# First stage of an audio-tower kernel on Trainium2: the zero fill asked for earlier, both halves of the logits ahead of the tap stores, the casts of the mixed sequence beside its sum

## The chip, the cores and the metric

The kernel runs on one core of one Trainium2 chip. The metric is the device time of one execution in microseconds (us); lower is better. The kernel before took 1567.82 us, the median of 3 runs (1564.41 to 1570.62).

## The reference, cut to what matters

The input x is (4, 750, 128). It goes through five blocks, each added to the running hidden state: a token mixer with a convolution, causal attention, an arithmetic block that leaves these inputs as its layer norm gives them, attention over 7200 given keys, and a mixture of 64 experts. The change lies in the first block, before the convolution:

```python
logits = (x @ Wl.T + bl).reshape(Bq, Tq, H, K)          # H = 4 heads, K = 31 taps
logits = jnp.where(valid[None, :, None, :], logits, -jnp.inf)
w = jax.nn.softmax(logits, axis=-1)                     # 31 weights for each token and head
xg = x.reshape(Bq, Tq, H, d)[:, jnp.clip(pos, 0, Tq - 1)]
y = jnp.einsum('bthk,btkhd->bthd', w, xg).reshape(Bq, Tq, Cq)   # dynamic depthwise mix
y = y.transpose(0, 2, 1) + bias[None, :, None]
z = jax.lax.conv_general_dilated(y, Wc, (1,), 'VALID', ...)     # 128 -> 512, 31 taps
z = jax.nn.selu((z + bc[None, :, None]).transpose(0, 2, 1))
return z @ W2.T + b2
```

## The kernel before, in words

Each engine has its own program, written out by hand, and semaphores tie them together. The kernel works through 4 batches. For each, the mixer of the next batch runs beside the convolution of this one; only for batch 0 the mixer runs alone, ahead of everything, in the order of the list `MIX_ALONE`. Every engine walks that list and does its share of each step.

The steps for a batch, with k = 0 and 1 for the first and second half of its 768 padded tokens (4 windows of 96 tokens each):

- `logits`: TensorE makes the logits of 4 windows in PSUM; VectorE adds the bias (L1150) and, at the edge, the mask (L1155), takes the maximum (L1157) and subtracts it (L1158), which counts up `shifted`; ScalarE applies the exponential (L885).
- `taps`: VectorE sums, inverts and scales (L1163 to L1165), which counts up `w_ready`; ScalarE then issues the DMA that writes the half's weights into a band matrix in DRAM, `band_dram` (L889): 96 x 16 rows of 31 values, at places shifted by one from token to token. Everything else in that matrix must be zero. So at the start ScalarE asks for a zero fill of it, in two DMAs of 768 rows of 252 values each (L878), from a tile that POOL has cleared (`zero_ready`), and each tap store waits for `zero_out`.
- `band` and `apply`, for each window j = 0 to 7: SyncE loads window j of the band and a piece of x (L596, L598), for windows 0 to 3 after the first tap store has landed (`s_written[0]`), for windows 4 to 7 after the second (`s_written[1]`); TensorE transposes the band (L1613), ScalarE copies it out of PSUM (L893), TensorE multiplies (L1619), VectorE adds the bias into `ytmp` (L1171). The loads of windows 6 and 7 also wait until windows 0 and 1 have been applied.
- `split`: VectorE clears the end of `ytmp` (L1175) and sums neighbours into `xsum` (L1177, L1178); ScalarE casts three streams to 16 bits, the even and the odd half of `ytmp` and `xsum` (L900), and VectorE subtracts each cast to get its low part (L1182), which counts up `y_ready`, for which the convolution's first product on TensorE waits (L1729 to L1731).
- `high`, `low`, `sums`: the convolution's weights, 8 pieces of 1 MB (`WcT`), are split in the same way (L907, L909, L1190, L913, L1200), with POOL adding even and odd taps (L726). POOL asks for piece 0 once the first small loads are in (`mix_in`), and for pieces 1 and 2 once the second tap store has landed (L730, L735).

ScalarE's program runs in order: while it waits to issue a tap store, nothing behind it on ScalarE starts. The same holds for VectorE's waits.

Of the kernel before, what the change touches and what calls it, by code (L numbers as in the profile page):

```python
# [81 lines left out]
             + [x for j in range(NW) for x in (("band", j), ("apply", j))] + [("split", 0)])  # L82


MIX_ALONE = ([("logits", 0), ("taps", 0), ("logits", 1), ("taps", 1), ("high", 0), ("low", 0), ("band", 0)]
             + [x for j in range(NW - 1) for x in (("band", j + 1), ("apply", j))]
             + [("apply", NW - 1), ("split", 0), ("high", 1), ("low", 1), ("sums", 0), ("sums", 1)])

# [217 lines left out]
def tower(nc, d, out):  # L306
    ctx = ExitStack()
    with ctx:
# [61 lines left out]
        for n in range(2):  # L370
# [121 lines left out]


        names = """mix_in const_in ones_ready warm_done gated_ready dve_own pool_own wprod_ps wprod_sb zero_ready zero_out
            x_in shifted exp_done w_ready ysum_ready y_hi_done y_ready
            shared_full act_read dve_read wc_hi_ready wc_lo_ready wc_sum wc_sum_hi wc_ready
            prod_full prod_free zneg_ready zexp_done z_ready ones_columns
            s_full s_free t_full t_free nmax_ready norm_done var_ready rstd_ready q_hi_done q_done
# [5 lines left out]
        s = {n: sem(n) for n in names}  # L504
# [364 lines left out]
        def _(act):  # L869
# [2 lines left out]

            act.wait_ge(s["ones_ready"], 1)
            a.activation(warm[:], ones[:, 0:1], ACT.Exp).then_inc(s["warm_done"], 1)
            act.wait_ge(s["mix_in"], MIX_IN)
            act.wait_ge(s["zero_ready"], 1)
            for n in range(2):
                act.dma_start(band_dram.rearrange("p i (a n) -> p i a n", a=2)[:, :, n],  # L878
# [3 lines left out]
            def mix(b, what, k):  # L882
                if what == "logits":
                    act.wait_ge(s["shifted"], 2 * b + k + 1)
                    a.activation(taps[k], taps[k], ACT.Exp).then_inc(s["exp_done"], 1)  # L885
                elif what == "taps":
                    act.wait_ge(s["zero_out"], 32)
                    act.wait_ge(s["w_ready"], 2 * b + k + 1)
                    act.dma_start(band_taps(GW * k), taps[k]).then_inc(s_written[k], 16)  # L889
                elif what == "band":  # L890
                    turn, bk = shared(b, what, k)
                    act.wait_ge(s["shared_full"], turn)
                    a.activation(bandT[k % 2 * (b == 0)], bank(bk, WIN)[:, 0:HEADS * WT], ACT.Copy  # L893
                                 ).then_inc(s["act_read"], 1)
                elif what == "split":

                    act.wait_ge(s["ysum_ready"], b + 1)
                    y = ytmp.rearrange("p (n two) -> p n two", two=2)
                    for n, src in enumerate((y[:, :, 0], y[:, :, 1], xsum)):
                        a.activation(ys[b % 2][n][0], src, ACT.Copy).then_inc(s["y_hi_done"], 1)  # L900

                elif what == "high":

                    e, o = taps_of(k)
                    at = 8 * (k % 2)
                    act.wait_ge(s_wc[k % 2], 16 * (k // 2 + 1))
                    a.activation(wc[0][0][:, k // 2, at:at + 8], e, ACT.Copy, scale=W_SCALE)  # L907
                    n = 8 - k % 2
                    a.activation(wc[1][0][:, k // 2, at:at + n], o[:, 0:n], ACT.Copy, scale=W_SCALE  # L909
                                 ).then_inc(s["wc_hi_ready"], 1)  # L910
                elif what == "sums":
                    act.wait_ge(s["wc_sum"], k + 1)
                    a.activation(wc[2][0][:, k // 2, 8 * (k % 2):8 * (k % 2) + 8], wc_s[k % 2], ACT.Copy, scale=W_SCALE  # L913
                                 ).then_inc(s["wc_sum_hi"], 1)
# [223 lines left out]
        def _(dve):  # L1138
# [5 lines left out]
            def mix(b, what, k):  # L1144
# [28 lines left out]
                elif what == "split":  # L1173

                    own.link(v.memset(ytmp[:, T_IN:TP], 0.0))  # L1175
                    y = ytmp.rearrange("p (n two) -> p n two", two=2)
                    own.link(v.tensor_tensor(xsum[:, 0:XP - 1], y[:, 0:XP - 1, 1], y[:, 1:XP, 0], ALU.add))  # L1177
                    own.link(v.tensor_copy(xsum[:, XP - 1:XP], y[:, XP - 1:XP, 1]))  # L1178
# [961 lines left out]
```

## Time and profile before

| | us |
|---|---|
| median of the 3 runs | 1567.82 |
| the profiled execution's own time | 1562.61 |
| its span, from the first to the last instruction | 1560.8 |
| TensorE (matmul) busy | 1471.8 |
| VectorE busy | 1027.2 |
| ScalarE busy | 722.9 |
| GpSimd (POOL) busy | 576.7 |

The profiled execution took 1.8 us more than its span, the time that lies around the instructions. Busy time is summed for each engine by itself; a matmul's span overlaps the next one's, so a busy TensorE is not one at its peak. All times below are counted from the start of the span.

### The profile page before, as it was taken

The page shows a single profiled execution, that of the slowest core. Times are in us where ns is not written, and L with a number is a line of the kernel's source. Part 1 is how long each engine was busy: PE and PEld are TensorE (multiplying, and loading weights), DVE is VectorE, ACT ScalarE, POOL GpSimd, SP SyncE. Part 2 cuts the span into 40 slices and gives each one's busy share as a digit, 9 for nine tenths or more (in the row PEclk, how much of TensorE's full clock was granted, in tenths as well). Part 3 has the DMA queues.
Part 4 walks back from the last instruction along what each step waited for, and adds up shares of the span by engine and source line. Part 5 has one row for each costly group of instructions (what it writes and reads, how often), then busy time and mean ns, then how long its engine had stood idle before and what let it go on. Part 6 is the DMA issues. An engine that isn't in the chain of part 4 may idle for free.

```text
span 1560.8 us, 30456 instructions
## 1 busy us (share of the span) xinstructions
PE 1471.8 (94%) x11724; PEld 990.5 (63%) x11724; DVE 1027.2 (66%) x1973; ACT 722.9 (46%) x1272; POOL 576.7 (37%) x632
## 2 busy tenths in 40 slices
PE   2799999999999899999999999999999999999998
PEld 2456766766666677777777777778875444444444
DVE  2754434655566667677877787755647877876766
ACT  1331222122111255566655556557665665555654
POOL 2220001001101478603460237002995564555655
PEclk9999999999999999999999999999999999999999
DMA  7441110110000278703260225000233443344543
GB/s 192 111 130 31 24 35 18 31 34 21 22 21 28 71 159 187 172 2 63 62 164 6 64 62 136 6 20 2 84 90 111 120 142 110 120 137 117 151 129 107
DMA packets 143906, 128.47 MB, mean 82 GB/s; under 512 B 86970, under 2 KB 124306, under 8 KB 142738
## 3 DMA queue, kind: packets, MB, share of 16 engines
q1 hardware_dynamic: 127186, 110.65, 27.0%
q0 software_dynamic: 2272, 12.06, 2.5%
q10 hardware_dynamic: 14304, 3.81, 1.3%
q8 instruction: 94, 1.54, 0.4%
q14 instruction: 50, 0.41, 0.1%
HBM read 106.24 MB, written 5.28 MB: 71 GB/s over the span
## 4 chain that ended last, share of the span: by engine, by line
PE 66%; POOL 11%; DVE 9%; DMA 6%; ACT 3%; issue 2%; SPq 2%; POOLq 0%; DVEq 0%; ACTq 0%
PE ps L1729 6%; PE ps L1731 5%; PE ps L1730 5%; PE ps L1995 5%; PE ps L1996 5%; PE ps L1997 5%; PE ps L1937 3%; PE ps L1931 3%; PE ps L1932 3%; DMA region_k<-region_c 3%; PE ps L1866 3%; PE ps L1901 2%; PE ps L1890 2%; PE ps L1896 2%; PE ps L1891 2%; PE ps L2007 2%
## 5 line engine op out<-in xcount | busy, mean ns | idle before, releaser
L992 ACT ACTIVATE region_c<-ps 128x720 f16<-128x720 f32 (+1 forms) x228 | 175.3, 769 | 232.8 <-PE ps L1901 232.8
L859 POOL TENSOR_TENSOR region_k<-region_c,region_k 128x480 f16<-128x480 f32 x198 | 216.8, 1096 | 164.8 <-ACT region_k L1113 164.6
L1353 DVE TENSOR_TENSOR region_c<-ps,region_c 128x720 f16<-128x720 f32 (+1 forms) x228 | 205.9, 903 | 96.8 <-ACT ps L993 94.6
L1729 PE MATMUL ps<-region_k 128*128 128x360 f16 (+1 forms) x752 | 240.7, 320 | 2.7 <-DVE region_k L1182 2.7
L1730 PE MATMUL ps<-region_k 128*128 128x360 f16 (+1 forms) x752 | 239.8, 319 | 0.0
L1731 PE MATMUL ps<-region_k 128*128 128x360 f16 (+1 forms) x752 | 239.8, 319 | 0.0
L1358 DVE TENSOR_REDUCE region_c<-ps 120x1 f32<-120x512 f32 x252 | 173.3, 688 | 75.4 <-PE ps L1866 72.9
L1931 PE MATMUL ps<-region_k,region_c 128*120 128x129 f16 (+1 forms) x1368 | 179.0, 220 | 1.9 <-ACT region_c L992 1.9
L1932 PE MATMUL ps<-region_k,region_c 128*120 128x128 f16 (+1 forms) x1368 | 178.1, 219 | 0.0
L993 ACT ACTIVATE ps<-ps 128x720 f32<-128x720 f32 (+1 forms) x228 | 174.6, 766 | 0.0
L743 POOL TENSOR_TENSOR vare<-mv,eps 120x6 f32<-120x6 f32 x20 | 3.9, 197 | 452.0 <-DVE mv L1261 452.0
L1931 PEld LDWEIGHTS ps<-region_k,region_c 128*120 128x120 f16 (+1 forms) x1368 | 162.6, 133 | 12.4 <-ACT region_c L992 2.5
L1546 DVE SCALAR_TENSOR_TENSOR ps<-ps,gates 128x480 f32<-128x480 f32 x192 | 127.9, 666 | 57.8 <-PE ps L1997 42.0
L1932 PEld LDWEIGHTS ps<-region_k,region_c 128*120 128x120 f16 (+1 forms) x1368 | 158.9, 133 | 9.8
L1107 ACT ACTIVATE region_k<-ps 128x480 f32<-128x480 f32 x198 | 111.8, 565 | 88.7 <-PE ps L1997 88.3
L1995 PE MATMUL ps<-region_b,region_k 128*128 128x480 f16 x396 | 146.2, 369 | 5.6 <-POOL region_k L855 3.4
L1113 ACT ACTIVATE region_k<-region_c 128x480 f16<-128x480 f32 x198 | 118.5, 599 | 64.8 <-DVE region_c L1552 64.4
L1996 PE MATMUL ps<-region_b,region_k 128*128 128x480 f16 x396 | 146.1, 369 | 0.0
L1997 PE MATMUL ps<-region_b,region_k 128*128 128x480 f16 x396 | 146.0, 369 | 0.0
L1890 PE MATMUL ps<-region_b,region_k 128*128 128x360 f16 (+1 forms) x456 | 141.7, 316 | 1.0 <-DVEq L1236 1.0
L1891 PE MATMUL ps<-region_b,region_k 128*128 128x360 f16 (+1 forms) x456 | 141.5, 316 | 0.0
L1552 DVE TENSOR_TENSOR region_c<-region_k,ps 128x480 f32<-128x480 f32 x192 | 125.7, 654 | 21.4 <-ACT region_k L1107 4.2
(275 smaller groups left out, 2725.0 us busy)
## 6 DMA issues: line engine op xcount, KB each, us to landing
gates<-gates_dram SPq DMA_DIRECT2D x384, 120.0 KB, 2.8
region_c<-in_k SPq DMA_DIRECT2D x56, 256.0 KB, 2.9
region_c<-in_v SPq DMA_DIRECT2D x56, 256.0 KB, 3.1
region_c<-in_WcT POOLq DMA_DIRECT2D x8, 1024.0 KB, 6.2
region_c<-in_experts SPq DMA_DIRECT2D x18, 352.0 KB, 3.0
gates<-band_dram SPq DMA_DIRECT2D x26, 189.0 KB
region_c<-in_k POOLq DMA_DIRECT2D x14, 256.0 KB, 3.0
region_k<-region_c SPq DMA_TRANSPOSE x120, 3.1
```

Source lines behind the costliest of these rows:

```text
L859: g.tensor_tensor(a_lo[u], ac[u], a_hi[u], ALU.subtract).then_inc(s["a_lo_ready"], 1)
L992: a.activation(halves(p_hi[u][0:parts]), st, ACT.Exp).then_inc(s["p_hi_ready"], 1)
L993: a.activation(st, st, ACT.Exp).then_inc(s["exp_sum"], 1)
L1353: v.tensor_tensor(halves(p_lo[u][0:parts]), two(2 * u, parts), halves(p_hi[u][0:parts]), ALU.subtract).then_inc(s["lo_ready"], 1)
L1729: mm(o, wh[:, m, j], xh[:, j:j + w], start=(j == 0), stop=False)
L1730: mm(o, wh[:, m, j], xl[:, j:j + w], start=False, stop=False)
L1731: last = mm(o, wl[:, m, j], xh[:, j:j + w], start=False, stop=(j == n - 1))
L1931: mm(sums(r), ph, vh, start=t == 0 and r % 3 == 0, stop=False, skip_group_check=True)
L1932: mm(sums(r, C), ph, vl, start=False, stop=False, skip_group_check=True)
L1995: mm(o, wh[:, bass.ds(sq * 128, 128)], xh, start=True, stop=False)
L1996: mm(o, wh[:, bass.ds(sq * 128, 128)], xl, start=False, stop=False)
L1997: last = mm(o, wl[:, bass.ds(sq * 128, 128)], xh, start=False, stop=True)
```

## The change

Three edits in the first stage. ScalarE no longer waits for `mix_in` ahead of the zero fill, only for POOL's cleared tile. In `MIX_ALONE` the step `("logits", 1)` now stands ahead of `("taps", 0)`; the later batches' list has that order already. In the step `split`, a new semaphore `y_mixed` is raised by VectorE once `ytmp` is whole; ScalarE casts the two halves of `ytmp` after that and waits for `ysum_ready` only ahead of the third cast. This third edit works in all four batches.

```diff
-MIX_ALONE = ([("logits", 0), ("taps", 0), ("logits", 1), ("taps", 1), ("high", 0), ("low", 0), ("band", 0)]
+MIX_ALONE = ([("logits", 0), ("logits", 1), ("taps", 0), ("taps", 1), ("high", 0), ("low", 0), ("band", 0)]
...
             a.activation(warm[:], ones[:, 0:1], ACT.Exp).then_inc(s["warm_done"], 1)
-            act.wait_ge(s["mix_in"], MIX_IN)
             act.wait_ge(s["zero_ready"], 1)
...
                 elif what == "split":
 
-                    act.wait_ge(s["ysum_ready"], b + 1)
+                    act.wait_ge(s["y_mixed"], b + 1)
                     y = ytmp.rearrange("p (n two) -> p n two", two=2)
                     for n, src in enumerate((y[:, :, 0], y[:, :, 1], xsum)):
+                        if n == 2:
+                            act.wait_ge(s["ysum_ready"], b + 1)
                         a.activation(ys[b % 2][n][0], src, ACT.Copy).then_inc(s["y_hi_done"], 1)
...
                     own.link(v.memset(ytmp[:, T_IN:TP], 0.0))
+                    dve.sem_inc(s["y_mixed"], 1)
                     y = ytmp.rearrange("p (n two) -> p n two", two=2)
```

On VectorE (DVE), from its first instruction on, the order before is this; `gates` holds both halves' logits and taps, `region_c` the bias, mask and sums:

```order
L1150 TENSOR_TENSOR gates<-ps,region_c 96x496 [waits shared_full,mix_in]
L1155 TENSOR_TENSOR gates<-gates,region_c 96x124 [waits dve_own]
L1157 TENSOR_REDUCE region_c<-gates 96x16 [waits dve_own]
L1158 TENSOR_TENSOR gates<-gates,region_c 96x496 [waits dve_own]
L1163 TENSOR_REDUCE region_c<-gates 96x16 [waits exp_done,shifted]
L1164 RECIPROCAL region_c<-region_c 96x16 [waits dve_own]
L1165 TENSOR_TENSOR gates<-gates,region_c 96x496 [waits dve_own]
L1150 TENSOR_TENSOR gates<-ps,region_c 96x496 [waits shared_full]
```

And this is the order of the changed kernel at the same place (its lines are numbered one higher from here on):

```order
L1151 TENSOR_TENSOR gates<-ps,region_c 96x496 [waits shared_full,mix_in]
L1156 TENSOR_TENSOR gates<-gates,region_c 96x124 [waits dve_own]
L1158 TENSOR_REDUCE region_c<-gates 96x16 [waits dve_own]
L1159 TENSOR_TENSOR gates<-gates,region_c 96x496 [waits dve_own]
L1151 TENSOR_TENSOR gates<-ps,region_c 96x496 [waits shared_full,shifted]
L1156 TENSOR_TENSOR gates<-gates,region_c 96x124 [waits dve_own]
L1158 TENSOR_REDUCE region_c<-gates 96x16 [waits dve_own]
L1159 TENSOR_TENSOR gates<-gates,region_c 96x496 [waits dve_own]
L1164 TENSOR_REDUCE region_c<-gates 96x16 [waits exp_done,shifted]
L1165 RECIPROCAL region_c<-region_c 96x16 [waits dve_own]
L1166 TENSOR_TENSOR gates<-gates,region_c 96x496 [waits dve_own]
```

The second half's four logits instructions now stand ahead of the first half's taps instead of behind them.

On ScalarE (ACT), from the warm-up exponential to the first weight cast, the order before is this:

```order
L874 ACTIVATE warm<-ones 128x1 [waits ones_ready]
L878 DMA band_dram<-gates 768x1x252 [waits zero_ready,mix_in]
L878 DMA band_dram<-gates 768x1x252
L885 ACTIVATE gates<-gates 96x496 [waits shifted]
L889 DMA band_dram<-gates 96x16x31 [waits w_ready,zero_out]
L885 ACTIVATE gates<-gates 96x496 [waits shifted]
L889 DMA band_dram<-gates 96x16x31 [waits w_ready,zero_out]
L907 ACTIVATE region_k<-region_c 128x1024 [waits wc_in0]
```

And this is the order of the changed kernel:

```order
L874 ACTIVATE warm<-ones 128x1 [waits ones_ready]
L877 DMA band_dram<-gates 768x1x252 [waits zero_ready]
L877 DMA band_dram<-gates 768x1x252
L884 ACTIVATE gates<-gates 96x496 [waits shifted] x2
L888 DMA band_dram<-gates 96x16x31 [waits w_ready,zero_out] x2
L908 ACTIVATE region_k<-region_c 128x1024 [waits wc_in0]
```

The zero fill has lost a wait, and the second exponential now stands ahead of the first tap store, so that the two tap stores follow each other.

## Rows read from the trace of the kernel before

**Rows 1.** Busy times by stage: PE, PEld, DVE, ACT, POOL, then PEclk, DMA share, GB/s

```profile
0.00:24.50 24.50, 3.62 (x16) 3.29 (x16) 8.66 (x15) 4.72 (x6) 4.63 (x14) 1.00 0.64 162
24.50:48.00 23.50, 10.96 (x97) 6.55 (x98) 5.37 (x15) 5.16 (x11) 3.44 (x3) 1.00 0.75 196
48.00:88.00 40.00, 34.06 (x194) 21.32 (x195) 34.30 (x40) 14.31 (x21) 9.61 (x6) 0.91 0.41 116
88.00:420.00 332.00, 323.10 (x2317) 217.13 (x2315) 165.31 (x418) 74.61 (x167) 29.36 (x44) 1.00 0.13 36
```

**Rows 2.** The chain that ended last, 0 to 48 us: start, us, what

```profile
3.05 2.34 DMA tokb<-in_tok_bias
...
6.12 12.09 DMA band_dram<-gates
...
18.23 6.28 DMA band_dram<-gates
...
24.89 6.00 DMA region_k<-band_dram
...
32.72 9.14 DMA region_k<-in_xw
```

**Rows 3.** Timeline, 0 to 30 us: start, us, instruction, [idle before <-releaser]

```profile
2.49 0.20 ACT L874 ACTIVATE warm<-ones 128x1 f32<-128x1 f32 x1 [0.49 <-POOL ones L713]
2.58 0.43 SPq L577 DMA_DIRECT2D ident<-in_ident  x1
...
5.41 1.38 ACTq L878 DMA_DIRECT2D band_dram<-gates  x2
...
16.13 2.33 POOL L726 TENSOR_TENSOR region_b<-region_c 128x1024 f32<-128x1024 f32 x1 [9.68 <-DMA region_c<-in_WcT]
...
21.12 0.31 ACTq L889 DMA_DIRECT2D band_dram<-gates  x1
...
29.91 0.57 POOL L730 DMA_DIRECT2D region_c<-in_WcT  x1 [11.45 <-DMA band_dram<-gates]
```

**Rows 4.** Timeline of VectorE, 4 to 20 us

```profile
7.52 0.67 DVE L1150 TENSOR_TENSOR gates<-ps,region_c 96x496 f32<-96x496 f32 x1 [7.52 <-PE ps L1610]
...
10.79 0.67 DVE L1163 TENSOR_REDUCE region_c<-gates 96x16 f32<-96x496 f32 x1 [0.76 <-ACT gates L885]
...
12.36 0.66 DVE L1150 TENSOR_TENSOR gates<-ps,region_c 96x496 f32<-96x496 f32 x1
...
14.19 0.67 DVE L1158 TENSOR_TENSOR gates<-gates,region_c 96x496 f32<-96x496 f32 x1
```

**Rows 5.** Stretches of 1 us, columns as in Rows 1

```profile
7.00:8.00 1.00, 1.00 (x6) 1.00 (x6) 0.48 (x1) 0.00 (x0) 0.00 (x0) 1.00 0.98 225
...
17.00:18.00 1.00, 0.00 (x0) 0.00 (x0) 0.00 (x0) 0.00 (x0) 1.00 (x1) 1.00 0.04 13
```

**Rows 6.** ScalarE's DMA queue, 24.5 to 26 us: packets, MB, share of 16 engines

```profile
q10 hardware_dynamic: 3, 0.00, 0.1%
```

**Rows 7.** The first four tap stores (L889, 0 to 100 us)

```profile
DMA to landing us min/median/max: 6.3/6.9/8.5
```

**Rows 8.** Timeline, 30 to 75 us

```profile
45.81 0.07 DVE L1175 MEMSET region_c<- 128x18 f32 x1 [0.18 <-DVE region_c L1171]
...
46.76 0.97 ACT L900 ACTIVATE region_k<-region_c 128x384 f16<-128x384 f32 x2 [2.12 <-DVEq L1179]
47.33 1.03 DVE L1182 TENSOR_TENSOR region_k<-region_c,region_k 128x384 f16<-128x384 f32 x2 [0.67 <-ACT region_k L900]
...
47.95 0.48 PE L1729 MATMUL ps<-region_k 128*128 128x361 f16 x1 [2.70 <-DVE region_k L1182]
...
49.96 2.23 DVE L1190 SCALAR_TENSOR_TENSOR region_k<-region_c,region_k 128x1024 f16<-128x1024 f32 x2 [1.14 <-ACT region_k L909]
...
53.48 3.18 POOL L726 TENSOR_TENSOR region_b<-region_c 128x1024 f32<-128x1024 f32 x1 [0.17 <-DVE region_k L1200]
...
54.38 4.50 DVE L1190 SCALAR_TENSOR_TENSOR region_k<-region_c,region_k 128x1024 f16<-128x1024 f32 x2
```

More of the change, by code:

```diff
@@ L494, in tower @@
         names = """mix_in const_in ones_ready warm_done gated_ready dve_own pool_own wprod_ps wprod_sb zero_ready zero_out
-            x_in shifted exp_done w_ready ysum_ready y_hi_done y_ready
+            x_in shifted exp_done w_ready y_mixed ysum_ready y_hi_done y_ready
             shared_full act_read dve_read wc_hi_ready wc_lo_ready wc_sum wc_sum_hi wc_ready
```

## The prediction, made before the changed kernel was run

> **What bounds the kernel now.** I read the busy times by stage first, then the chain of waits through the first 48 us, then the timeline around each place that the change touches.
>
> By stage [rows 1], TensorE is nearly full from 88 us on (323.10 of 332 us up to 420). Before that it isn't: 3.62 of the first 24.5 us, 10.96 of the next 23.5, and from 48 to 88 us VectorE, at 34.30 of 40, is as busy as TensorE. So the change works in the one stretch of 48 us where no compute engine is the bound. What it saves there moves the start of all later work, since nothing later waits for anything but its predecessors: every load behind it is released by a semaphore of this stage.
>
> The chain [rows 2] names what bounds those 48 us: DMAs to and from the band matrix. The zero fill is asked for at 5.41, its second half at 6.12, and lands 12.09 us later, at 18.2. The first tap store leaves at 18.23 and lands at 24.5; band loads follow, then the load of window 6 with its piece of x, asked for at 32.72 and there at 41.9; then the last windows, the split, the convolution at 47.95 [rows 8]. The tap store's weights had long been there: the first half's taps were finished on VectorE at 12.4, where L1150 of the second half follows them [rows 4]. So the first tap store waits for the zero fill alone, by 5.8 us. The second half's exponential stands behind that store on ScalarE and its taps are late for it; the second store leaves at 21.12 [rows 3].
>
> **Edit 1, the zero fill.** ScalarE is free at 2.49 + 0.20 = 2.7 [rows 3], POOL's cleared tile is older than the `ones` that released ScalarE, so the fill is asked for 5.41 - 2.7 = 2.7 us earlier. If it lands 12.1 us after its second issue as before, that is 18.2 - 2.7 = 15.5. The bounds: nothing, if the fill only gets in line with the loads of x and of the first weight piece; DMA's share is 0.98 in the stretch from 7 to 8 us [rows 5], so the engines are full there. At most 3.9 us, for then the first half's taps would bind (below). For a value near 2.7 speaks that the fill moves into a time when the engines had room (0.64 busy on average over 24.5 us [rows 1]), that its last part runs at a share of 0.04 from 17 to 18 us, behind nobody [rows 5], and that the weight piece, which competes for the same engines, still isn't asked for before the small loads have landed. I take 2.7.
>
> What it costs: the fill now runs beside the identity's and the bias's loads (issued at 2.58 and 3.05, the last landed at 5.4 [rows 2, 3]). Call their delay d. Everything on VectorE then starts d later, at 7.5 + d. I take d = 1 us, about the time of one more row of small transfers per engine, with 0 and 7 as ends (7 is the fill's whole length: 2 x 768 x 252 values of 4 bytes are 1.55 MB, at the 225 GB/s of [rows 5]).
>
> The Trainium skill ("DMA: Bandwidth & Descriptors", section "Queues, rings and completion order") says that an engine empties a whole packet of some 9 to 17 descriptors of one ring before it turns to the next, which speaks against this edit: a load of a few bytes waits for a bundle of the fill's rows at each turn. No run here shows it yet; by it d could be 2, and the sum would be 0.8 less.
>
> **Edit 2, both logits first.** On VectorE the first half's logits take 7.52 to 10.0, the second half's block from 12.36 to 14.86, 2.5 us, the taps of a half from 10.79 to 12.4, 1.65 us [rows 4]. In the new order: logits 10.1 to 12.6, taps 0 to 14.3, taps 1 to 16.0, all plus d; the exponentials lie beside the other half's work, so the 0.76 us that VectorE waited goes. The first half's taps are ready at 14.3 + d = 15.3, 2.9 us later than before, and still inside the fill's 15.5: that is the cover, and it is nearly used up. The first store leaves at about 15.5, the gain 2.7. Both stores now follow each other; the second can leave at 16.0 + d = 17.0, 4.1 us sooner than before.
>
> Does the earlier second store help? It lands at 29.6 to 29.9 before [rows 3], and the four first stores take 6.3 to 8.5 us [rows 7]; the 8.5 is this one. The first store's weights land 6.28 us after issue. Of the second store's, ScalarE's queue moved only 3 packets after 24.5 [rows 6], yet it landed 5 us later: its writes were already handed over and waited behind something. 24.5 + 5.1 = 29.6 reads like one store's writes drained behind the other's, 5.1 us each. If so, landing 1 follows landing 0 by 5 us wherever it is issued, and edit 2 gives nothing beyond edit 1. If instead each store lands a fixed time after issue, it comes at 17.0 + 6.3 to 8.5, 23.3 to 25.5, up to 4.1 us sooner and so 1.4 beyond edit 1's 2.7. I take 0.5, near the row of the 5.1 us. Behind that landing hang the loads of windows 4 to 7 and POOL's weight pieces 1 and 2, 2 MB, beside which window 6 took 9.14 us [rows 2]; they move with it.
>
> Another cost: POOL's first sum runs from 16.13 to 18.46 [rows 3], now beside the second half's taps. A VectorE pair that takes 2.23 us alone (with one of its two a little shorter) took 4.50 beside such a sum [rows 8]. So the last tap instruction may end at 18.46 + 0.67 = 19.1 instead of 17.0. Against a drain that ends at 15.5 + 11.4 = 26.9 this costs at most 19.1 + 8.5 - 26.9 = 0.7 us; I count it in the range. The Trainium skill says in "GPSIMD Engine Reference", section "Architecture", that GpSimd's read and write port is shared with VectorE; the trace agrees, 4.50 against 2.23.
>
> **Edit 3, the casts.** ScalarE starts the casts at 46.76, VectorE's clearing ended at 45.88 [rows 8]. With one semaphore step between (about 0.1 us) the first cast starts at 46.0 and ends 0.5 later; VectorE, free of the sum at 46.7, then starts L1182 at 46.75 instead of 47.33: the convolution starts 0.6 us sooner. ScalarE's third cast ends 0.75 us sooner, so the weight casts behind it and VectorE's L1190 at 49.96 move by 0.75, and that is the chain from there on. I take 0.7, bounds 0.5 and 0.8. In batches 1 to 3 the same edit takes VectorE's wait of 0.67 away, but there TensorE is full (rows 1, 88 to 420) and y is needed later: nothing, at most 3 x 0.6.
>
> **The sum.** 2.7 + 0.5 + 0.7 = 3.9 us. Against the profiled execution, 1562.6 (span 1560.8, 1.8 around it), that is 1558.7. The median of the runs shown is 5.2 above the profiled execution, so I put the changed kernel's median at 1567.8 - 3.9 = 1563.9.
>
> **The rivals.**
>
> *The fill comes no sooner.* It shares full engines with x and the weight piece, and ends with them at 18. For: the share of 0.98. Against: the idle engines at 17 us. Then only edit 3 and the second store count: 0.7 to 1.5 us, a median of 1566.7.
>
> *Stores land a fixed time after issue.* For: the middle of the first four stores is 6.9 us, so three of them took near 7 at most [rows 7]. Against: the 5 us without packets. The second landing comes 4.1 us or more sooner, band loads meet no unfinished store and may save a quarter of the 6.00 us of the chain's band load [rows 2]; gain 4.1 + 0.7 + up to 1.5, about 6 us, a median of 1561.8. The Trainium skill, same page as above, section "Anatomy of one DMA — SWDGE (gpsimd) path", treats setup and completion as one fixed cost of about 2 us; the trace doesn't agree for these stores, with 5 us after the last packets of the second one alone.
>
> *The fill holds back the small loads.* The place is ScalarE's and SyncE's queues at 3 to 5 us. If the identity, mask and bias loads wait behind the fill, logits and taps wait, and the first store with them. It turns into a loss from d = 18.2 - 14.3 = 3.9 us on. With the whole fill ahead, d = 7, the taps are there at 21.3: 3.1 us late, less the 0.7 of edit 3, so 2.4 slower, a median of 1570.2. For: all queues share the same engines. Against: the loads are issued before the fill or at the same moment, and small.
>
> *The gain is swallowed later.* From 48 to 88 us VectorE and POOL collide by chance of timing (2.3 us in [rows 8] alone) and TensorE's granted clock is 0.91 on average [rows 1]; as the parts move by different amounts (0.6, 0.75, 3.2), one collision more costs 2.3 us: a gain of 1.6, a median of 1566.2.
>
> **How the numbers follow.** The forecast, a gain of 2.5 to 5 us: 0.55. No sooner fill: 0.15. Fixed landing: 0.15. Swallowed: 0.10. Small loads held back: 0.05. All of these lie within 8 us of the start: 0.5% of 1567.8 is 7.8 us, about what a measurement of this kernel can tell from no change. Its own three runs differ by 6.2 us, so a median may be off by 3. The time goes down to 1561.8 - 3 and up to 1566.7 + 2.3: the range is 1558 to 1569. Faster by more than 0.5% needs the fixed landing and luck, or a run of luck alone: 0.12. Slower by more than that needs a fault that I don't see: 0.03. Within: 0.85.
>
> **What would show it.** The zero fill's issue at 2.7 and its landing near 15.5; the first tap store at 15.5, released by the fill (or, if d is larger than I think, by L1166 on VectorE, which is the margin of 0.2 us); the second store within 2 us of it, and its landing, read from POOL's L730, near 26.5; L1184 on VectorE straight behind the sum without an idle of 0.67; the convolution's first product near 44.2 instead of 47.95; TensorE's busy time unchanged. The prediction is wrong if the first tap store leaves after 17 or before 14.5, if the landings of the two stores are less than 3 us apart, or if the convolution starts 3 to 4 us sooner and the end doesn't.

## The result and the profile after

The changed kernel takes 1563.66 us (median of 19 runs, 1558.97 to 1568.77) against 1569.27 us of the kernel before (19 runs, 1562.83 to 1570.62). The ratio is 0.997, with a 95% interval of 0.996 to 0.998: 0.3% less, about 4.7 us, between 3 and 6. The forecast was 1563.9 us, a gain of 3.9. A second set of runs on another occasion (experiment e5 below) gave 0.9974 (0.996 to 0.9988).

The profiled execution of the changed kernel doesn't show that gain: it took 1564.24 us, 1.6 more than the one of before. So the first question is where in that execution the time went. The timeline of its first 30 us (start, us, instruction, what ended the idle time before it) answers to [rows 3]:

```profile
2.50 0.20 ACT L874 ACTIVATE warm<-ones 128x1 f32<-128x1 f32 x1 [0.49 <-POOL ones L713]
2.50 1.38 ACTq L877 DMA_DIRECT2D band_dram<-gates  x2
...
6.64 3.62 PE L1612 MATMUL ps<-region_c 128*96 128x124 f32 x16 [6.64 <-DMA tokb<-in_tok_bias]
...
14.79 0.67 DVE L1166 TENSOR_TENSOR gates<-gates,region_c 96x496 f32<-96x496 f32 x1
...
15.55 1.87 ACTq L888 DMA_DIRECT2D band_dram<-gates  x2
16.07 0.25 DVE L1165 RECIPROCAL region_c<-region_c 96x16 f32<-96x16 f32 x1
16.35 0.67 DVE L1166 TENSOR_TENSOR gates<-gates,region_c 96x496 f32<-96x496 f32 x1
16.60 2.63 POOL L726 TENSOR_TENSOR region_b<-region_c 128x1024 f32<-128x1024 f32 x1 [8.94 <-DMA region_c<-in_WcT]
...
23.51 1.72 SPq L596 DMA_DIRECT2D region_k<-band_dram  x4
...
27.70 0.58 POOL L730 DMA_DIRECT2D region_c<-in_WcT  x1 [8.47 <-DMA band_dram<-gates]
```

The fill is asked for at 2.5 instead of 5.4. The first tap store leaves at 15.55 instead of 18.23, and it leaves right behind L1166 on VectorE (14.79 + 0.67 = 15.46): the taps release it, no longer the fill. The first landing comes at 23.5 (24.5 before), the second at 27.4 to 27.7 (29.6 to 29.9). The fill's own line (L877) and that of the first four tap stores (L888, up to 100 us) show how long they took, to set beside the 12.09 us of the fill's second half in [rows 2] and beside [rows 7]:

```profile
L877 ACTq DMA_DIRECT2D band_dram<-gates x2: 665/671/677, 2.5 to 3.2; - x2
DMA to landing us min/median/max: 5.8/6.9/8.0
...
L888 ACTq DMA_DIRECT2D band_dram<-gates x4: 311/312/370, 15.5 to 73.5; - x4
DMA to landing us min/median/max: 7.2/8.1/10.3
```

The fill had landed by 3.2 + 8.0 = 11.2, four microseconds before anybody needed it. The split, from the timeline of 30 to 48 us, answers to [rows 8]:

```profile
42.78 0.07 DVE L1176 MEMSET region_c<- 128x18 f32 x1 [0.18 <-DVE region_c L1172]
42.95 0.98 ACT L901 ACTIVATE region_k<-region_c 128x384 f16<-128x384 f32 x2 [1.33 <-DVEq L1177]
43.01 0.56 DVE L1179 TENSOR_TENSOR gates<-region_c 128x383 f32<-128x383 f32 x1
...
43.90 1.03 DVE L1184 TENSOR_TENSOR region_k<-region_c,region_k 128x384 f16<-128x384 f32 x2
...
44.51 0.48 PE L1731 MATMUL ps<-region_k 128*128 128x361 f16 x1 [2.30 <-DVE region_k L1184]
...
46.18 2.23 DVE L1192 SCALAR_TENSOR_TENSOR region_k<-region_c,region_k 128x1024 f16<-128x1024 f32 x2 [0.79 <-ACT region_k L910]
```

The casts run beside the sum, VectorE goes from its sum to L1184 without the idle of 0.67, and the convolution starts at 44.51 instead of 47.95, 3.44 us sooner. VectorE's weight pair is 3.78 sooner (46.18 against 49.96).

What became of these 3.4 to 3.8 us shows in one instruction that every product has, VectorE's reading of the first partial product. These are its occurrences in the kernel before near 66, 92 and 258 us (VectorE's timeline):

```profile
66.52 0.54 DVE L1224 TENSOR_SCALAR region_c<-ps 128x361 f32<-128x361 f32 x1
...
91.87 0.54 DVE L1224 TENSOR_SCALAR region_c<-ps 128x361 f32<-128x361 f32 x1 [3.78 <-PE ps L1731]
...
257.94 0.53 DVE L1224 TENSOR_SCALAR region_c<-ps 128x361 f32<-128x361 f32 x1 [4.45 <-PE ps L1731]
```

and these the same in the changed kernel:

```profile
62.88 0.54 DVE L1226 TENSOR_SCALAR region_c<-ps 128x361 f32<-128x361 f32 x1
...
91.55 0.54 DVE L1226 TENSOR_SCALAR region_c<-ps 128x361 f32<-128x361 f32 x1 [7.25 <-PE ps L1733]
...
259.30 0.54 DVE L1226 TENSOR_SCALAR region_c<-ps 128x361 f32<-128x361 f32 x1 [6.12 <-PE ps L1733]
```

The shift is 3.64 us at 66, 0.32 at 92 and -1.36 at 258; between 92 and 226 us, and from 258 to 383, it stays the same to 0.1 us. So 3.3 us went between 66 and 92 us, 1.7 between 226 and 258. TensorE's wait from 50 to 95 us, and busy times by stretch in the changed kernel (columns as in [rows 1]), say what happened there:

```profile
PE ps L1615 <- DMA region_c<-in_xw: 4.9, 1, 4.9
...
80.00:85.00 5.00, 0.51 (x3) 0.51 (x4) 2.66 (x3) 1.83 (x2) 0.15 (x1) 0.84 0.37 93
85.00:90.00 5.00, 5.00 (x19) 2.59 (x18) 0.00 (x0) 3.22 (x4) 2.79 (x2) 0.50 0.68 225
...
226.00:258.00 32.00, 30.00 (x215) 19.97 (x213) 11.95 (x42) 8.31 (x22) 1.93 (x4) 0.95 0.06 17
```

TensorE waited 4.9 us for the next batch's first band window (L1615), and in the 5 us behind that wait its granted clock stood at 0.50, the level of 1.2 GHz: 19 matmuls instead of some 38. The kernel before has that wait too, 2.8 us, and no fall behind it. These are the first transposes behind the wait (L1613, L1615), the kernel before first, then the changed one:

```profile
87.59 0.55 PE L1613 MATMUL ps<-ident,gates 96*126 96x96 f32 x4 [2.82 <-DMA region_c<-in_xw]
...
84.49 0.90 PE L1615 MATMUL ps<-ident,gates 96*126 96x96 f32 x4 [4.89 <-DMA region_c<-in_xw]
```

From there to the mark at 92 it takes 91.87 - 87.59 = 4.28 us before, and 91.55 - 84.49 = 7.06 after. So the slower clock took 2.8 of the 3.3 us. The other 0.5 went ahead of it: the tap store of the next batch, for which this load waits, took 8.2 us (73.55 to 81.78) instead of 7.2 (77.18 to 84.43), and the load itself made up about half of that.

In the kernel before a fall of the clock lay elsewhere:

```profile
55.00:60.00 5.00, 1.88 (x13) 1.14 (x11) 4.85 (x4) 0.00 (x0) 2.23 (x2) 0.90 0.42 177
60.00:65.00 5.00, 5.00 (x20) 3.15 (x20) 4.75 (x5) 0.62 (x1) 2.36 (x2) 0.50 0.61 210
...
226.00:258.00 32.00, 30.02 (x233) 20.31 (x230) 12.31 (x43) 8.62 (x24) 1.92 (x4) 1.00 0.06 17
```

There VectorE was busy for 4.85 and 4.75 of 5 us and set the pace, so half speed on TensorE cost nothing that can be seen: from the first product to the mark at 66 it takes 18.57 us in this profile and 18.59 in experiment e12, where the clock stood at 1.00. One execution each can't tell whether the change moved the fall or chance did. The experiments had to.

### The profile page after: what moved, and what is told of

Read it like the earlier page. It is cut to its first block and busy times, and to the rows that moved or that the text cites. A ratio compares the mean times of both kernels' runs of the same rounds, so it can differ in the third digit from the quotient of the medians.

```text
span 1562.4 us, 30459 instructions
## 1 busy us (share of the span) xinstructions
PE 1474.2 (94%) x11724; PEld 990.9 (63%) x11724; DVE 1027.5 (66%) x1973; ACT 723.1 (46%) x1272; POOL 579.1 (37%) x632
```

## The experiments

Twelve further runs were made, nine of new kernels and three of kernels that had run already. Two questions led them: what each edit does to the start of the convolution, and why a start that is 3.4 us sooner isn't always seen at the end. For each kernel the start of the convolution's first product is given ("conv"), and the shift against the profile of the kernel before at 66 and at 92 us, read as above.

### e1: the zero fill alone

```diff
-            act.wait_ge(s["mix_in"], MIX_IN)
             act.wait_ge(s["zero_ready"], 1)
```

> The kernel before with only the zero fill asked for earlier. Theory (the fill is no longer what the first tap store waits for; the taps are): the fill is issued at 2.5 and lands near 11 us; the small loads land 1.2 us later than before (6.6 instead of 5.4), so the first half's taps are ready at 12.4 + 1.2 = 13.6 and the first store leaves at 13.7, the second, behind the second half's logits, at about 18.5. First landing 13.7 + 6.3 = 20.0, second 5 us or more behind it, 25 to 27. The convolution starts 2.5 to 4 us sooner than in the kernel before (47.95), near 44 to 45.5. Rival (the fill shares full engines and ends near 15.5 whatever is ahead of it): the first store leaves at 15.5.

Measured: 1560.71 us in its one run; conv 43.09, shifts -4.8 and -4.0. The fill landed at 3.2 + 8.4 = 11.6. The taps were ready at 14.21 + 0.67 = 14.9 and the first store left at 14.97, later than the 13.7 I gave, because the small loads came at 7.88 and not at 6.6. It landed 5.4 us after issue. The second left at 20.13 and took 6.7. The convolution started 0.9 us sooner than the earliest start that I gave. The theory holds in its main point: the taps release the store, and the fill is early. The delay d of the small loads isn't a constant: 1.2 us in the changed kernel, 2.5 here.

### e2: the order alone

```diff
-MIX_ALONE = ([("logits", 0), ("taps", 0), ("logits", 1), ("taps", 1), ...
+MIX_ALONE = ([("logits", 0), ("logits", 1), ("taps", 0), ("taps", 1), ...
```

> The kernel before with only both halves' logits ahead of the taps. The first store still waits for the fill, to 18.2; the second follows at about 18.7 instead of 21.1. Theory (writes of two stores drain one behind the other, and share): first landing 1 to 2 us later than before (25.5 to 26 instead of 24.5), second landing unchanged at 29.5 to 30; convolution at 48, no gain. Rival (a store lands a fixed time after issue): first landing 24.5, second near 26 to 27, convolution 2 to 3 us sooner.

Measured: 1564.0 us in its one run; conv 44.98, shifts -3.0 and -2.5. The fill landed at 17.2, and both stores left within 0.5 us. Timeline of the two stores and of the band loads that they release:

```profile
17.20 1.15 ACTq L889 DMA_DIRECT2D band_dram<-gates  x2
...
23.49 1.72 SPq L596 DMA_DIRECT2D region_k<-band_dram  x4
...
27.48 0.77 SPq L596 DMA_DIRECT2D gates<-band_dram  x2
```

The first landed after 6.3 us, the second 4.0 behind it, 9.8 after its issue at 17.67. Neither side has it all. The second landing is not where it was with an issue at 20.2 (27.9 in e3, e9 and e12), but 0.4 sooner for an issue 2.5 sooner: nearly all of the earlier issue is lost while both are under way. The first landing wasn't made later by 1 to 2 us, as I had said, but by 0.5 to 1.0 (5.3 to 5.8 in those three). The conv of 44.98 is 1.2 to 2.1 us sooner than in them (e3 without its edit, 46.18, e12 and e9), and 3 sooner than the 48 of the theory. The load of window 6 was asked for at the same time as in e9 and e12 (30.8) and came at 38.9 instead of 40.2 to 41.1; one profile can't tell whether the order did that.

### e3: the casts alone

```diff
-                    act.wait_ge(s["ysum_ready"], b + 1)
+                    act.wait_ge(s["y_mixed"], b + 1)
...
+                        if n == 2:
+                            act.wait_ge(s["ysum_ready"], b + 1)
```

> The kernel before with only the casts beside the sum. Everything up to the split at 45.8 as before; the first cast starts 0.65 us sooner, VectorE follows its sum without the idle of 0.67, the convolution's first product starts 0.6 us sooner (47.3 instead of 47.95), VectorE's next weight pair 0.75 sooner. The end moves by less than can be measured.

Measured: 1563.02 us in its one run; conv 45.77, shifts -2.4 and -2.0. The clearing of `ytmp` came at 44.04 and not at 45.81, since the fill landed at 17.3 in this execution and not at 18.2: this edit, which can't touch the first 44 us, had its clearing 1.8 us sooner, by the scatter of DMAs alone. From the clearing's start to the first product it takes 1.73 us, against 2.14 in [rows 8]: 0.41 gained, where I had forecast 0.6. The casts start 0.16 behind the clearing and the sum 0.22, side by side, as this timeline shows (columns as above):

```profile
44.04 0.07 DVE L1177 MEMSET region_c<- 128x18 f32 x1 [0.18 <-DVE region_c L1173]
44.20 0.98 ACT L902 ACTIVATE region_k<-region_c 128x384 f16<-128x384 f32 x2 [1.33 <-DVEq L1178]
44.26 0.56 DVE L1180 TENSOR_TENSOR gates<-region_c 128x383 f32<-128x383 f32 x1
```

### e4 and e8: fill and casts, the old order

```diff
-MIX_ALONE = ([("logits", 0), ("logits", 1), ("taps", 0), ("taps", 1), ...
+MIX_ALONE = ([("logits", 0), ("taps", 0), ("logits", 1), ("taps", 1), ...
```

(against the changed kernel)

> The changed kernel with the old order of logits and taps, so edits 1 and 3 without edit 2. If the two stores drain one behind the other and slow each other (first landing took 8.0 us in the changed kernel, 6.3 in the one before), edit 2 gives nothing: first store at 13.7, landing at 20.0, second store at 18.5, landing at 25 to 27, against 23.5 and 27.4 in the changed kernel; convolution at 43.5 to 44.5, within 1 us of the changed kernel's 44.5, and the same time, 0.2 to 0.4% below the kernel before. Rival (edit 2 is what brought the second store sooner): the second landing comes at 28 or later, the convolution at 45 or later.

> Edits 1 and 3 without edit 2, on the same chip as the whole change. Theory (edit 2 makes the first tap store later, by 1.9 us at 15.5 against 13.6, and the two stores slow each other): the convolution starts 1.5 to 3 us sooner than with the whole change, the time is 0.1 to 0.2% lower. Rival (the two orders are equal, the difference was one chip or one execution): convolution within 1 us, times equal.

Measured: ratios to the kernel before of 0.999 (0.9977 to 1.0003) and 0.9984 (0.9968 to 1.0); medians 1561.01 and 1561.54; conv 42.09 and 44.04; shifts -6.1 and -7.2 in the one, -4.1 and -5.4 in the other. The first store left at 13.60 and 13.99, the second at 19.92 and 19.15; landings near 19.4 and 26.5, and 19.7 and 25.5. On the chip of e8 the whole change (e5) had 1558.89 and a ratio of 0.9974 (0.996 to 0.9988), and its convolution started 0.8 us sooner than e8's, not 1.5 to 3 us later as I had expected.

So over all profiles the convolution starts no later without the new order, on average sooner, and yet the time is not lower, as I had expected of e8, but if anything higher. The same shows with the later band window of e7 and e10 below: without the new order 0.9964 (0.995 to 0.9979), with it 0.9939 (0.9923 to 0.9955), though on two chips, at starts of 44.41 and 44.56. The intervals overlap each time. What edit 2 is worth beside edit 1 stays open; the start of the convolution explains nothing of it.

### e5: the change once more

The kernel is the changed one, unaltered.

> The changed kernel once more. Theory (the gain of the first stage is carried to the end whole, and what differs between executions is when TensorE's granted clock falls): the convolution starts within 1 us of 44.5; the shift against the kernel before stays constant to 0.1 us over whole stretches and jumps only where a stretch shows a clock under 1.00. Time 0.1 to 0.4% below the kernel before. Rival (the gain is given back by one fixed cause at the load of the next batch's first band window): the shift shrinks by about 3 us at 84 us again.

Measured: 1558.89 us, ratio 0.9974 (0.996 to 0.9988); conv 43.24, shifts -4.9 and -3.3, and again 1.7 lost from 226 to 258. The shift is constant between the steps, and the clock falls at the same two places as in the first profile of the change. This is the stretch behind the band wait, then the first transpose behind the wait and the mark:

```profile
80.00:85.00 5.00, 3.54 (x14) 2.18 (x15) 2.36 (x2) 3.15 (x5) 1.41 (x2) 0.54 0.39 97
85.00:90.00 5.00, 5.00 (x33) 2.62 (x32) 1.30 (x2) 0.61 (x1) 1.52 (x1) 0.77 0.54 204
...
81.46 0.90 PE L1615 MATMUL ps<-ident,gates 96*126 96x96 f32 x4 [3.13 <-DMA region_c<-in_xw]
...
88.55 0.54 DVE L1226 TENSOR_SCALAR region_c<-ps 128x361 f32<-128x361 f32 x1 [5.54 <-PE ps L1733]
```

From the end of the wait to the mark it took 88.55 - 81.46 = 7.09 us, against 4.28 in the kernel before: the fall cost 2.8 us again. Only 1.6 were lost between the marks, because the load that ended the wait came sooner (the tap store ahead of it took 6.2 us instead of 8.2). The shift shrank at the same place again, as the rival had it.

### e6: the second store held until the first has landed

```diff
                     act.wait_ge(s["w_ready"], 2 * b + k + 1)
+                    if (b, k) == (0, 1):
+                        act.wait_ge(s_written[0], 16)
```

> The changed kernel, with the second tap store issued only when the first has landed. Theory (two stores in flight slow each other: landings of 8.0 and 10.3 us in the changed kernel): the first now lands 5.5 to 6.5 us after issue, near 21.5, the second 6.5 to 8 us after its own, near 29; the convolution starts at 45 to 46.5. Rival (the first store's 8.0 us had another cause, the pieces of x and of the weights that were still under way): the first store again takes about 8 us.

Measured: 1561.42 us in its one run; conv 45.74, shifts -2.4 and -0.8. The first store took 5.1 us, the second, issued at 21.41, 6.6 us. With the second 1.5 us behind it the first had taken 8.0 (the changed kernel), 6.9 (e5) and 6.7 (e11). The first weight piece, which was still under way, isn't the cause: in e4 and e8 the first store ran beside it for 2 us and more, and took 5.8 and 5.7. The theory holds: two stores in flight slow each other. Holding the second costs more than that, since it starts from 21.4.

### e7: fill and casts, and the next batch's first band window later

```diff
-        times = [LONG.get(x[2:], 1) for x in row]
+        times = [LONG.get(x[2:], 1) + 2 * (b == 0 and x[2:] == ("taps", 1)) for x in row]
```

(against e4)

> Edits 1 and 3 without edit 2, and the next batch's first band window two quarters of a product later in batch 0's order (a quarter is 12 matmuls, 1.8 us). TensorE waited 2.8 to 4.9 us there for the band load. Theory: the wait goes, and with it the fall of the clock behind it: 3 to 5 us under the same kernel without the later band, 0.4 to 0.7% under the kernel before. Rival (VectorE's order sets the pace of that stretch): the wait turns up at the next product and the time stays.

Measured: 1558.13 us, ratio 0.9964 (0.995 to 0.9979), 3.4 us under e8 on the same chip; conv 44.41, shifts -3.7 and -7.8. TensorE's wait for the band load is gone, the clock stands at 1.00 from 70 to 95 us, and the stretch from 66 to 92 us gives back 4.0 us where the change had lost 3.3 and 1.6.

### e9: the kernel before once more

The kernel is the one before, unaltered.

> The kernel before once more, for a second profile of it. Theory: the first tap store leaves when the zero fill lands, at 17.2 to 18.3; the convolution starts between 46.4 and 48, the scatter being that of the DMAs. Rival: 47.95 is exact, and the 46.4 that the kernel with only the casts implies (45.8 + 0.6) was that edit's doing.

Measured: 1561.49 us in its one run; conv 47.11, first store at 17.38. With e3 and e12, in which nothing ahead of the landings differs from the kernel before, the first store left at 17.3 to 17.4 in three executions of four, and 18.23 was the late one. The kernel before has its start at 46.3 to 48.0; e12's is 46.26.

### e10: the whole change and the later band window

The edit is that of e7, made in the changed kernel.

> The whole change, with the next batch's first band window two quarters later. Theory (TensorE's wait of 3.1 to 4.9 us for that load, and a fall of the clock right behind it, are what ate part of the gain): no wait there, a shift against the kernel before that grows by 3 to 4 us between 67 and 92 us; time 0.4 to 0.7% below the kernel before. Rival: the order of logits and taps matters more than this, and the time is above that of edits 1 and 3 with the later band (0.36% below).

Measured: 1554.76 us (1553.24 to 1558.02), ratio 0.9939 (0.9923 to 0.9955): 0.6% less than the kernel before, and the fastest of all. Conv 44.56, shifts -3.6 and -7.6. Stretches of its profile:

```profile
75.00:80.00 5.00, 5.00 (x34) 3.30 (x32) 4.09 (x9) 2.62 (x8) 0.00 (x0) 1.00 0.51 127
80.00:85.00 5.00, 5.00 (x37) 3.27 (x35) 3.22 (x5) 4.03 (x5) 0.13 (x1) 1.00 0.40 107
85.00:90.00 5.00, 4.66 (x36) 2.56 (x34) 5.00 (x3) 1.05 (x2) 3.32 (x2) 1.00 0.76 255
```

TensorE is full where the changed kernel had 0.51 of 5 us, at full clock. Its start at 44.56 is the same as the changed kernel's 44.51, so from there on the two profiles differ by the band window: 4.0 us gained at 92 against 3.3 lost, 7.3 in this pair. Of the 4.0, 0.6 are given back by the mark at 258 us, in e7 and e12 too, beside the 1.7 of the fall between 226 and 258 that e7 and e10 both show.

### e11: work in the wait

```diff
                 elif what == "band":
                     u, n = band_buffer(b, k)
+                    if (b, k) == (1, 0):
+                        for n_fill in range(18):
+                            mm(bank(7)[:, 0:HALF], wc[0][0][:, 0, n_fill % 8], ys[0][0][0][:, 0:HALF], start=True, stop=True)
```

(against the changed kernel)

> The whole change, with 18 matmuls of 360 columns, whose result nobody reads, in TensorE's program right ahead of its wait for the next batch's first band window; they fill the wait with work and take no more than 3 us. Theory (the clock falls to its lower level in the 5 us behind that idle stretch, 0.50 to 0.84 in four profiles of five with the wait, and the products behind it run at half speed on the path): the clock stays at 1.00 from 75 to 95 us, the shift at 92 us is 1 to 3 us better than in the two profiles of the change, time 0 to 0.2% below the change. Rival (the fall comes by itself, whatever TensorE does): 0.5 to 0.8 somewhere in 75 to 95 us again, no gain.

Measured: 1558.71 us, ratio 0.996 (0.9945 to 0.9976); conv 43.19, shifts -4.9 and -6.1. The 18 matmuls took 2.91 us, and TensorE then waited only 0.38:

```profile
78.18 2.91 PE L1604 MATMUL ps<-region_k 128*128 128x360 f16 x18
81.47 0.55 PE L1618 MATMUL ps<-ident,gates 96*126 96x96 f32 x4 [0.38 <-DMA region_c<-in_xw]
```

The clock stayed at 1.00 from 75 to 95 us, and the shift grew by 1.2 us where the change had lost 3.3 and 1.6. The mark at 92 came at

```profile
85.75 0.54 DVE L1226 TENSOR_SCALAR region_c<-ps 128x361 f32<-128x361 f32 x1 [2.79 <-PE ps L1736]
```

4.28 us behind the first transpose. e5 is the close pair: the same start (43.24, here 43.19), the same end of the wait (81.46, here 81.47), and 7.09 us from there on. No work was saved here, the band came no sooner; what went is the idle stretch and the fall, and the 2.8 us are the price of the fall alone. That the filling is what kept the clock up is likely but not shown by one profile, since e4 and e8 kept theirs with the idle wait. The time lies under that of the change by 0.1%, within both intervals, and doesn't decide it.

### e12: the kernel before with the later band window

The edit is that of e7, made in the kernel before.

> The kernel before, with only the next batch's first band window two quarters later. Theory: the wait of 2.8 us goes, 0.1 to 0.3% below the kernel before, and together with the 0.3% of the whole change that makes what e10 shows. Rival (in the kernel before, VectorE's order bounds that stretch, so the wait was free): no difference.

Measured: 1559.49 us, ratio 0.9972 (0.9961 to 0.9984); shifts -1.7 and -5.7. The wait in the kernel before wasn't free, although no fall stands behind it. 0.9972 x 0.997 = 0.9942, near the 0.9939 of e10: within the intervals the two gains add.

### Both orders side by side

| kernel | conv | shift at 66 | at 92 | clock in the two stretches from 80 to 90 us |
|---|---|---|---|---|
| before | 47.95 | 0 | 0 | 1.00, 1.00 |
| e9, before again | 47.11 | -0.8 | -1.4 | 1.00, 1.00 |
| the change | 44.51 | -3.6 | -0.3 | 0.84, 0.50 |
| e5, the change again | 43.24 | -4.9 | -3.3 | 0.54, 0.77 |
| e4, without edit 2 | 42.09 | -6.1 | -7.2 | 1.00, 1.00 |
| e8, without edit 2 | 44.04 | -4.1 | -5.4 | 1.00, 1.00 |
| e11, work in the wait | 43.19 | -4.9 | -6.1 | 1.00, 1.00 |
| e10, later band window | 44.56 | -3.6 | -7.6 | 1.00, 1.00 |

From the end of the wait to the mark at 92 it takes 4.28 us in the five profiles where the clock stayed at 1.00 (before, e9, e4, e8, e11). It takes 5.95 to 5.96 in e1, e2 and e3, where the lower of the two stretches has 0.66 to 0.77, and 7.06 to 7.17 in the change, e5 and e6, where it has 0.50 to 0.54. So the fall costs 1.7 us there or 2.8 to 2.9; the other differences between the two shift columns come from the time at which the band load lands. A wait of 2.9 to 3.3 us stood ahead of five of these six falls, but e4 and e8 had waits of 3.2 and 3.0 us, the kernel before 2.8 and 2.6, and kept the clock.

The second fall costs 1.7 us between 226 and 258. In the change and e5 it stands right behind a wait of TensorE of 2.0 us that ends at 253.4 and 250.4 us, at a clock of 0.51 from 254 to 256 us in the change. It is in the change, e5, e1, e2, e3, e6, e7 and e10 (0.95 over that stretch), and not in the kernel before, e9 and e12, nor in e4, e8 and e11. The kernel before waits there too, 1.98 us, and keeps the clock.

So neither fall needs the whole change, for each of its edits alone has both. But the three kernels that were profiled twice showed the same both times: the kernel before no fall, the change both falls, edits 1 and 3 none. Whether the fall goes by the kernel or by the execution is therefore not shown. Against a steady cost of the change speak the medians: 3.6 us sooner less 2.8 and 1.7 would be a loss, and they show a gain of 4.1 and 4.7. With that the profiled pair is accounted for: 3.6 us at the mark at 66, less 2.8 for the first fall, 0.5 for a later load and 1.7 for the second fall, leaves the -1.4 at 258.

## Why the prediction was right, and where it was not

**The size.** Forecast 3.9 us; measured 4.7 (3 to 6) and, on another occasion, 4.1 (2 to 6). By the start of the convolution it is 47.95, 47.11, 46.26 and e3's 45.77 + 0.41, a mean of 46.9, against 44.51, 43.24, 44.56 and 43.19 of the four kernels with the whole change, a mean of 43.9: 3.0 us. The forecast of "near 44.2" for a start of 47.95 was met by the profile, 44.51; that the 47.95 itself was a late one of a scatter of 1.7 us was not foreseen, and one profile can't show it. That the median came within 0.3 us of the 1563.9 is luck: the median of the kernel before moved from 1567.82 to 1569.27 with more runs, and the two medians differ by 5.6 us.

Why the measured gain is above the 3.0 us of the start is not shown, but the mean granted clock of each execution gives a hint. The clocks lie in two groups, 0.978 to 0.985 and 0.989 to 0.997, and in each group the executions with the higher clock are the shorter ones. On the chip of e5, at the top of the upper group (0.994 or more), the median is 1559.6 for the kernel before and 1558.3 for the change; at the top of the lower group (0.982 to 0.984) it is 1560.8 and 1559.4. That is 1.3 to 1.4 us in both. But only 8 of the 28 executions of the kernel before lie at these tops, and 9 of the 12 of the change. So a part of the gain there goes with the clock and not with the earlier start, and whether the change brings that or chance does stays open.

**The last sign of being wrong.** "The convolution starts 3 to 4 us sooner and the end doesn't": the profiled pair shows just this, 3.44 us and an end 1.6 us later. The medians don't.

**Edit 1, a term mis-sized and a cover that was not there.** I priced the fill at 2.7 us sooner, on the ground that it would take 12.1 us from its issue as before. It took 8.0, and landed at 11.2 instead of 15.5. (The 12.1 was itself long: 11.2 to 11.3 in e2, e3, e9 and e12.) The DMA queues show where the time went. These are the rows of the kernel before from 10 to 12 us, the weight piece's queue (q0) and the fill's (q10), then the fill's in the changed kernel from 3 to 9 us (packets, MB, share of 16 engines):

```profile
q0 software_dynamic: 62, 0.49, 63.6%
q10 hardware_dynamic: 79, 0.08, 11.3%
...
q10 hardware_dynamic: 1321, 1.31, 74.6%
```

In the kernel before the fill moved only 0.08 MB in these 2 us while the weight piece moved 0.49; now 1.31 of its 1.55 MB are through before the piece's first packets at 9 us. No experiment moved the weight piece alone, so that its company is the whole cause is a reading of these rows. So the rival of a fill that comes no sooner falls. The fill came 7 us sooner, the taps became what the first store waits for, at 15.46, and the store left at 15.55. I had put it there for the wrong reason, and met the time by luck, because the taps, at 14.3 + d, happened to be ready just where I had the fill land. The text gave this case as its bound, 3.9 us less d: 18.23 - 15.55 = 2.68 is that bound, 3.9 - 1.2. The delay d, taken at 1 us, was 1.2 in this profile, and 1.1 to 2.5 in the eight other profiles with the early fill; that stays under the 3.9 us from which the rival of the held small loads counts a loss. The Trainium skill ("DMA: Bandwidth & Descriptors", section "Queues, rings and completion order") says that an engine empties a whole packet of descriptors of one ring before it turns to the next. The estimate of 2 us that the prediction tied to it lies inside 1.1 to 2.5; the trace doesn't show the turns, only the delay.

**Edit 2, right that it gives next to nothing, wrong about the first landing.** The landing of the second store was put at 26.5 to 26.9 and came at 27.4; those of the other kernels with the whole change came at 25.5 (e5), 26.5 (e11) and 27.2 (e10). What I left out is that the second store slows the first: 5.0 to 5.8 us with nothing behind it or with the second 3 us or more behind, 6.3 in one such case ([rows 2]), and 6.7 to 8.0 with the second 1.5 us behind. So edit 2 moves the second landing forward and the first one back. In the profile the store left 2.7 us sooner, but the first landing came only 1.0 sooner and the second 2.2. The clearing came 3.0 sooner all the same, because the load of window 6 took 7.9 us (30.98 to 38.88) instead of the 9.14 of [rows 2]. So the steps of the sum did not hold one by one, and its total was met in part by luck. Its 0.5 us of the sum is not confirmed: with the fill early, the convolution starts at 43.9 on average with the new order and at 43.3 without (e4, e8, e7, and e1 less 0.4). The rival of a landing at a fixed time falls: the first store took 5.0 to 8.0 us and the second 6.4 to 10.3, for one and the same kind of store. (The section "Anatomy of one DMA — SWDGE (gpsimd) path" that the prediction names beside this rival stands in the Trainium skill's page "DMA: Bandwidth & Descriptors", and its 2 us are for DMAs that GpSimd issues; the tap stores are issued by ScalarE.)

**Edit 2 beside POOL's sum.** In the profile of the change the second half's last tap instruction ran at 16.35, ahead of POOL's sum by 0.25 us, and cost nothing. In e10, where the small loads were later, it took 2.40 instead of 0.67 us, and the second store left at 19.9. The collision is real; whether it comes depends on when the sum starts against it.

**Edit 3.** Forecast 0.6 for the first product and 0.75 for the chain behind it. From the clearing to the first product e3 and the changed kernel (44.51 - 42.78) both have 1.73 us instead of 2.14: 0.41, a little under the forecast. The weight pair came 3.78 us sooner and the clearing 3.03 (42.78 against 45.81): the difference is 0.75, as forecast. In the sum 0.7 is a little high for the first product and right for the chain behind it.

**The rival that was taken too lightly.** "The gain is swallowed later" had 0.10. In the profiled execution of the change it is what happened, and more so: 3.3 us from 66 to 92, not the 2.3 of one more collision. The mechanism was another one than I had priced, though: not VectorE and POOL, whose collisions moved along with the rest (L1156 still took 2.93 us, L1166 still 3.16), but TensorE's clock behind its wait at the band load, 2.8 of the 3.3. The prediction names the clock there, 0.91 in [rows 1], and gives it no price. That 0.91 was the fall at 60 us, which cost nothing. Over many runs the gain is not swallowed, as the medians show.

**The chances.** "Within 0.5%" had 0.85, and 0.3% is what came.

## What to carry to other kernels

Where a store waits for a slow fill, moving the fill first can help by more than its own shift if it leaves the company of another large transfer (7 us for 2.9 here), and then the store's second condition sets the time; work out that one before pricing the first. Two stores of small rows to DRAM slow each other when both are under way, so issuing the second at once delays the first. And a gain of a few microseconds is read at marks along the timeline of several executions, not from one span: here most of what moved between marks was TensorE's clock, which fell behind two idle waits, and removing one of these waits (e12, 0.28%) was worth about as much as the whole change.

## What the runs showed of the hardware

- The granted clock fell, to 0.50 over 5 us at the deepest, behind waits of TensorE of 2.9 to 4.9 us in six of the ten profiles in which TensorE sat idle for the band load, and each fall cost 1.7 to 2.9 us there. In the other four (both of the kernel before, e4, e8) it stayed at 1.00 behind waits of 2.6 to 3.2 us. With the wait filled by matmuls that nobody reads (e11), or with other work (e7, e10, e12), it stood at 1.00.
- The same fall near 60 us, where VectorE set the pace, cost nothing: 18.57 us to the next mark with it, 18.59 without.
- A tap store of 1536 rows of 124 bytes to DRAM landed 5.0 to 6.3 us after issue when the next one was issued 2.9 us or more behind it, and up to 10.3 us when the other one was 1.5 us ahead of it.
- Loads of 0.5 to 64 KB came 1.1 to 2.5 us later when a fill of 1.5 MB was issued 0.1 us ahead of the identity's load, and it varied from one execution to the next.
- A VectorE instruction of 0.67 us took 2.40 and 2.17 us beside a sum on POOL (e10, e4), as it took 3.16 in both kernels near 70 us.
